# The order of loads, stores and transposes at the start of an attention kernel

**Profile.** How to read it: one execution, slowest core, us unless ns; L and a number is a source line. 1 busy time by engine, 2 the same in 40 slices (tenths; PEclk the granted TensorE clock), 3 DMA queues, 4 the chain that set the end, 5 groups by cost and what they waited for, 6 DMA issues and landing times.

```text
span 2505.1 us, 54200 instructions
## 1 busy us (share of the span) xinstructions
PE 2373.3 (95%) x20772; PEld 1525.8 (61%) x20772; DVE 2091.6 (83%) x3371; ACT 1828.3 (73%) x2836; POOL 639.7 (26%) x451
## 2 busy tenths in 40 slices
PE   5679898989899999999999999999999999999899
PEld 0345555555466666666666666666666666666678
DVE  6748888888878888888888888888888888888876
ACT  4457788888777787777777877877777777777732
POOL 0013333332322223233222232332222222222100
PEclk7799999999999999999999999999999999999999
DMA  9789899999999999999999999999998888888871
GB/s 384 205 238 222 179 190 188 194 181 213 188 210 178 208 190 191 192 186 227 195 219 193 197 187 199 192 183 217 210 184 170 180 166 161 176 160 173 174 191 51
DMA packets 1234656, 484.98 MB, mean 194 GB/s; under 512 B 1139552, under 2 KB 1197792, under 8 KB 1231968
## 3 DMA queue, kind: packets, MB, share of 16 engines
q1 hardware_dynamic: 1233248, 473.14, 90.0%
q10 hardware_dynamic: 1152, 8.39, 0.8%
HBM read 137.20 MB, written 56.66 MB: 77 GB/s over the span
## 4 chain that ended last, share of the span: by engine, by line
PE 61%; DVE 19%; issue 5%; SPq 5%; ACT 4%; DMA 2%; POOL 1%; ACTq 0%; POOLq 0%
PE proj L1022 30%; PE scores L964 10%; DVE neg L1550 8%; PE values L983 8%; PE proj L1047 8%; DVE p_pair L1559 6%; SPq L772 3%; ACT p_pair L1201 2%; DVE bias L1553 2%; PE proj L1052 1%; PE misc L1064 1%; ACT late L1193 1%; DMA w_sb<-w_dram 1%; PE values L998 1%; PE values L990 1%
## 5 line engine op out<-in xcount | busy, mean ns | idle before, releaser
L1022 PE MATMUL proj<-w_sb,xn_sb 128*128 128x384 f16 x6144 | 1038.4, 328 | 25.8 <-DMA w_sb<-w_dram 14.8
L1193 ACT ACTIVATE late<-scores,bias,l_scale 128x1024 f32<-128x1024 f32 x512 | 616.3, 1204 | 346.5 <-DVE bias L1553 327.7
L1022 PEld LDWEIGHTS proj<-w_sb,xn_sb 128*128 128x128 f16 x6144 | 588.5, 98 | 432.9 <-issue 30.1
L1559 DVE TENSOR_TENSOR p_pair<-late,p_pair 128x1024 f16<-128x1024 f32 x512 | 616.6, 1246 | 125.5 <-ACT p_pair L1201 125.5
L1550 DVE TENSOR_REDUCE neg<-scores 128x1 f32<-128x1024 f32 x512 | 623.6, 1218 | 112.6 <-PE scores L964 109.4
L1201 ACT ACTIVATE p_pair<-late 128x1024 f16<-128x1024 f32 x512 | 511.3, 1051 | 0.0
L964 PE MATMUL scores<-late 64*128 64x512 f16 x3072 | 380.5, 381 | 26.9 <-ACT late L1193 24.8
L983 PE MATMUL values<-pT,v_pair 128*64 128x256 f16 x6144 | 390.1, 277 | 14.7 <-ACT inv_row L1261 14.7
L983 PEld LDWEIGHTS values<-pT,v_pair 128*64 128x64 f16 x6144 | 319.3, 111 | 95.0 <-issue 71.4
L1466 POOL TENSOR_TENSOR rs<-ms,power 128x16 f32<-128x16 f32 x63 | 183.1, 2907 | 402.0 <-DVE ms L1573 401.7
L1047 PE MATMUL proj<-late,wo 128*128 128x256 f16 x2304 | 267.7, 273 | 1.7 <-issue 1.7
(11 more groups left out here) (181 smaller groups left out, 2025.2 us busy)
## 6 DMA issues: line engine op xcount, KB each, us to landing
w_sb<-w_dram SPq DMA_DIRECT2D x121, 384.0 KB, 4.1
o_dram<-oT_pair SPq DMA_DIRECT2D x124, 128.0 KB, 2.4
out<-late SPq DMA_DIRECT2D x54, 256.0 KB, 2.8
x_in<-in_x SPq DMA_DIRECT2D x25, 512.0 KB, 4.5
late<-in_x SPq DMA_DIRECT2D x25, 512.0 KB, 4.1
wq_raw<-in_L_cond_W_qkv SPq DMA_DIRECT2D x8, 1536.0 KB, 15.2
late<-o_dram SPq DMA_DIRECT2D x12, 1024.0 KB, 6.3
xn_dram<-late SPq DMA_DIRECT2D x21, 512.0 KB, 3.3
```

The lines of the kernel that those rows point to most:

```text
L1022: last = nc.tensor.matmul(proj[:, t % 2, 0:6 * DH], xn_sb[:, t, i * K + c, :], w_sb[:, c, j, :], start=(c == 0 and i == j == 0), stop=(c = ...
L1193: nc.scalar.activation(prob[:, h, :], scores[:, h, :], ACT.Exp, bias=bias[:, s:s + 1], scale=const["l_scale"][:, 0:1], accum_out=total[:, ...
L1559: nc.vector.tensor_tensor(p_pair[:, s % 4, 1, :], prob[:, h, :], p_pair[:, s % 4, 0, :], ALU.subtract).then_inc(lo_done, 1)
```

**Old kernel.**

- median of three runs: 2501.24 us
- the profiled execution's own time: 2506.95 us
- span of the profile: 2505.1 us
- TensorE busy (matmul): 2373.3 us, 95%
- VectorE, ScalarE, GpSimd busy: 83%, 73%, 26%
- mean granted clock of TensorE: 0.979
- first slice of 40 (62.6 us): TensorE, VectorE, ScalarE, DMA busy: 50%, 60%, 40%, 90% or more
- most later slices: TensorE busy, DMA busy: 90% or more, 80% or more
- chain of waits: TensorE, VectorE, issue, SyncE's queue, ScalarE, DMA: 61%, 19%, 5%, 5%, 4%, 2%

**Task.**

```python
def attention(x, emb, W_emb, b_emb, g_norm, W_qkv, g_q, g_k, W_out):     # emb is cond_2048, (4, 1, 1024)
    scale, shift = jnp.split(emb @ W_emb + b_emb, 2, axis=-1)             # W_emb (1024, 2048)
    xn = rms_norm(x, g_norm) * (1.0 + scale) + shift
    q, k, v = split_heads(xn @ W_qkv)                                     # W_qkv (1024, 3072)
    q, k = rms_norm(q, g_q), rms_norm(k, g_k)
    attn = softmax(q @ k.T * 64 ** -0.5)
    o = merge_heads(attn @ v)
    return o + o @ W_out

x = x + attention(x, cond_2048[:, None, :], ...)
out = x + causal_conv(x, cond_2048[:, None, :]) + b                       # 4 taps, depthwise
```

**Modification.** SyncE's queue in `prepare`: the eight x tiles are loaded behind all eight chunks of W_qkv (four of them stood between chunks 5, 6 and 7), and the stores of chunks 4, 5 and 1 to `w_dram` are issued there, between the copies of the first head pair's weights. SyncE's queue in `main`: no store stands between or right behind the eight tile transposes, and the load of the first tile of the next sequence is issued before the stores of chunks 2, 7 and 6. ScalarE's queue: each load of W_emb from the third on is issued one step earlier. TensorE: 26 instead of 14 dummy matmuls ahead of the first projection. Nothing that is computed changes.

```diff
--- before.py
+++ after.py
@@ -104,7 +104,7 @@
     B, N, D, K = dims(x, W_qkv)
     rows = B * K + 4 * K
     row_embb, row_g, row_cb = B * K, B * K + 2 * K, B * K + 3 * K
-    w0_in, wo = shared["w0_in"], const["wo"]
+    w0_in, wo_out, late_out, wo = shared["w0_in"], shared["wo_out"], shared["late_out"], const["wo"]
     with ExitStack() as ctx:
         def sb(name, shape, dt):
             return ctx.enter_context(nc.sbuf_tensor(name, shape, dt))
@@ -206,9 +206,9 @@
                 sp.dma_start(shared["w_sb"][:, c].rearrange("p s n -> p (s n)"),
                              pair_of(c)[:, 0].rearrange("p s n -> p (s n)")).then_inc(w0_in, 16)
 
-            def keep_wq(c):
+            def keep_wq(c, done):
                 sp.dma_start(w_dram[:, :, c].rearrange("h p s n -> p h (s n)"),
-                             pair_of(c).rearrange("p h s n -> p h (s n)")).then_inc(wq_out, 16)
+                             pair_of(c).rearrange("p h s n -> p h (s n)")).then_inc(done, 16)
 
             sp.dma_start(small[0:B * K, :], cond.rearrange("b (c p) -> (b c) p", p=P)).then_inc(small_in, 16)
             sp.dma_start(small[row_embb:row_g, :], b_emb.rearrange("(c p) -> c p", p=P)).then_inc(small_in, 16)
@@ -222,15 +222,17 @@
             for c in range(4, K):
                 load_wq(c)
                 first_w(c - 4)
-                if c in (5, 6):
-                    load_x(2 * c - 10)
-                    load_x(2 * c - 9)
-            for v in range(4, K):
+            for v in range(K):
                 load_x(v)
-            keep_wq(0)
-            keep_wq(3)
-            for c in range(4, K):
-                first_w(c)
+            keep_wq(0, wq_out)
+            keep_wq(3, wq_out)
+            first_w(4)
+            keep_wq(4, late_out[0])
+            first_w(5)
+            keep_wq(5, late_out[0])
+            first_w(6)
+            keep_wq(1, wo_out)
+            first_w(7)
             sp.wait_ge(wq_out, 32)
 
         @block.gpsimd
@@ -286,21 +288,20 @@
                     nc.scalar.activation(shared["rows"][:, i, k0 * P:k1 * P],
                                          ps_mod[:, i * D + k0 * P:i * D + k1 * P], ACT.Copy).then_inc(mod_cp, 1)
 
-            load_emb(0)
-            load_emb(1)
+            for c in range(3):
+                load_emb(c)
             high(0)
-            load_emb(2)
+            load_emb(3)
             wq_squares(1)
+            load_emb(4)
             high(1)
-            load_emb(3)
+            load_emb(5)
             high(2)
-            load_emb(4)
+            load_emb(6)
             wq_squares(3)
-            load_emb(5)
+            load_emb(7)
             high(3)
-            load_emb(6)
             high(4)
-            load_emb(7)
             wq_squares(5)
             high(5)
             act.wait_ge(emb_mm, K)
@@ -901,25 +902,11 @@
                             load_xn(u // K + 1, t)
 
             sp.dma_start(mod_dram.rearrange("b i k p -> (b i k) p"), shared["mod_rows"][:]).then_inc(mod_out, 16)
-            def keep_late(c):
-                sp.dma_start(w_dram[:, :, c].rearrange("h p s n -> p h (s n)"),
-                             late_chunk(late, c, K).rearrange("p h s n -> p h (s n)")
-                             ).then_inc(late_out[(c - FRONT) // 2], 16)
-
-            def keep_wo(c):
-                sp.dma_start(w_dram[:, :, c].rearrange("h p s n -> p h (s n)"),
-                             wo_chunk(const["wo"], c, K).rearrange("p h s n -> p h (s n)")).then_inc(wo_out, 16)
-
             def second_w(first, last, source):
                 sp.dma_start(w_sb[:, first:last], source).then_inc(w1_in, 16)
 
             for v in range(K):
                 transpose_x(v, first_pair[v % 4], xn_sb[:, v], xn_in[v])
-                if v == 1:
-                    keep_late(FRONT)
-                if v == 3:
-                    keep_late(FRONT + 1)
-            keep_wo(1)
             sp.wait_ge(qkv_mm, K)
             second_w(0, 1, w_dram[1, :, 0:1])
             second_w(1, 2, wo_chunk(const["wo"], 1, K)[:, 1:2])
@@ -929,10 +916,12 @@
             second_w(4, 6, w_dram[1, :, 4:6])
             for c in (6, 7):
                 second_w(c, c + 1, late_chunk(late, c, K)[:, 1:2])
-            keep_wo(2)
+            load_x(K)
+            sp.dma_start(w_dram[:, :, 2].rearrange("h p s n -> p h (s n)"),
+                         wo_chunk(const["wo"], 2, K).rearrange("p h s n -> p h (s n)")).then_inc(wo_out, 16)
             for c in (7, 6):
-                keep_late(c)
-            load_x(K)
+                sp.dma_start(w_dram[:, :, c].rearrange("h p s n -> p h (s n)"),
+                             late_chunk(late, c, K).rearrange("p h s n -> p h (s n)")).then_inc(late_out[1], 16)
             in_units(unit, sp, load_rows)
 
             for h in range(2):
@@ -1151,7 +1140,7 @@
                         stacks(w, 0, 0, misc[:], (qkv_ev, 0))
                         stacks(w, 0, 1, proj[:, 1, :], (qkv_ev, K * w + 8))
 
-            keep_clock(14)
+            keep_clock(26)
             for t in range(K):
                 project(0, t, 0, 4)
             stacks(0, 0, 0, misc[:], (qkv_ev, 0))
```

**Estimate beforehand.** Steady units were taken as bound by TensorE (95% busy) and untouched; gains come from the front, up to about 166 us, where each stage waits on the one before. 5 + 5 + 6 = 16 us gives 2485 us, range 2475 to 2497.

**Effect.** The edit hardly moved the run time (-0.27%).

The changed kernel takes 2492.73 us (median of 15 runs, 2487.21 to 2497.25) and the kernel before, measured beside it, 2498.58 us (15 runs, 2494.12 to 2502.47). The ratio is 0.9973 with a 95% interval of 0.9963 to 0.9983: a gain of 6 to 7 us (4 to 9 by the interval), about two fifths of the 16 us in the prediction, and just inside 0.3%.

A forecast was written before the change was run, and what follows sets the result against it.

The forecast's parts named there:

- The preparation, counted as 5 us: Preparation: VectorE's 6.85 us idle ahead of scale and shift shrinks as W_emb chunks come earlier; 5 us gained, between 0 and 9.
- the way to a slower kernel: Front: delayed W_qkv splits, stores holding weight copies and first transposes, and late rows give about 2510 us; chance of slower 0.05.
- The first projection, counted as 5 us: First projection: of TensorE's 7.7 us waiting for transposed tiles, 4 us go, and a full-clock first tile gives about 1.5 more.
- The further 1.5 us: First projection: the longer warm-up lets the first tile run at full clock, about 1.5 us.
- Unit 0, counted as 6 us of a 14.2 us wait: Start of unit 0: 12 us of ScalarE's x tile wait could go, but rows behind stores leave about 6 us gained.

**Why the prediction was wrong in its size.**

The forecast, faster, was right, but the gain is 6 to 7 us where I had counted 16, as 5 + 5 + 6 us for three stages, and where I had given 0.84 to more than 0.3%. That the time lay in the range (2475 to 2497) says little: the range was wide, and the kernel before had itself come out 2.7 us lower than the 2501.24 us from which I had subtracted. Main cause of the gain that there is: with no store between the eight tile transposes TensorE runs the first projection without its two later waits, 42.4 us from the begin of main to its end instead of 46.6. With this part put alone into the kernel before, it was again 42.4 us, and the kernel took 0.9983 of its time (0.9970 to 0.9995), about 4 us less (1.2 to 7.5 by the interval). The first x tile ahead of the stores adds 2 to 3 us, and it also keeps what the projection gained: without it, unit 0 took 1.5 to 3.8 us more than before from the end of the projection to its eighth pair of exponentials (84.4 us against 80.7 and 83.0), and with both it took 77.6 us. The preparation adds nothing, and that is about half of what the prediction had too much.

**The preparation, counted as 5 us, brought none.** I had looked at the chain of compute and at ScalarE's loads. There the forecast was right in kind: the work of VectorE ended 3.3 us earlier (85.5 instead of 88.8 us; 1.7 to 3.3 against the four traces with the old preparation), with the last chunk of W_qkv asked for 10 us later. The step that failed is one to which the sum gave nothing: the end of the preparation is also the end of SyncE's queue. That the stores moved forward would hold the copies of weights stood only in the way to a slower kernel. The change puts three stores of 1.5 MB into that queue, and behind a nearly idle stretch from 52 to 57 us the DMA engines were full until 93 us; the issue of the last copy of weights took 3.28 us where those early in the preparation took about 0.5, and main began at 89.8 us instead of 89.7 (88.0 to 89.7 in the four traces with the old preparation). With one of the three stores moved behind the tile transposes, that issue took 0.47 us and main began at 86.65 us, 3.15 us earlier, and all points up to the last pair of unit 0 came 2.8 to 3.2 us earlier. The Trainium skill, in "DMA: Bandwidth & Descriptors", section "Issuing engines are not separate DMA queues", says that transfers of scalar, sync and gpsimd all run on the same 16 DMA engines and interleave. The trace agrees: before the change, from 45 to 57 us, loads of W_emb on ScalarE's queue ran beside the transfers of SyncE's, and all together moved 413 to 438 GB/s; from 60 to 76 us, with over nine tenths of the bytes from SyncE's queue, it was 404 GB/s.

**The first projection, counted as 5 us, brought 4.2.** I had expected 4 us of waits for transposed tiles behind stores to go, and they went (1.18 + 2.83 us). The further 1.5 us, for a first tile at full clock after the longer warm-up, did not come. TensorE fell idle for 2.62 us between the 26 warm-up matmuls and the first tile, and from 99.4 to 103 us the granted clock was 0.55 (0.59 before the change), close to the lower level of 1.2 GHz. The kernel before with 14 warm-up matmuls and the stores moved took the same 42.4 us. In the trace with the rows of scale and shift ahead of the stores, which differs from the changed kernel only behind this stage, the warm-up happened to end at 98.3 us instead of 96.8. There TensorE idled 1.16 us, did the first two tiles in 7.97 us at a granted clock of 1.00, then waited 1.19 us for ScalarE to read the results, and came to 42.2 us from the begin of main, where the four other kernels with the stores moved came to 42.4 to 42.6. So a first tile at full clock was worth 0.1 to 0.4 us in this one trace. The Trainium skill, in "TensorE: Matmul & The Clock Gate", section "Part 1: The HAM clock gate", has the clock fall to 1.2 GHz when the engine was idle. These rows agree in kind: 0.55 behind 2.62 us of idle time, 1.00 behind 1.16 us.

**Unit 0, counted as 6 us of a 14.2 us wait, brought 2 to 3.** The mechanism was the forecast one: ScalarE's wait for the x tile fell from 14.20 to 1.44 us, and VectorE then stood 8.45 us for the rows of scale and shift, whose load takes 14.0 us behind the stores. The size was off. I let VectorE meet the rows at about 160 us instead of 166, but the rows, issued at 150.0 us and landing 11.5 us later, were there at 161.5 us, and they stay behind the same stores; that leaves 4.3 us and not 6. So it came out: the point where VectorE uses them moved from 165.8 to 157.4 us, and 4.2 of these 8.4 us are the projection's, counted already. The rows landed 24.8 us behind the end of the projection, against 25.1 before. Another 1.3 us went before the fourth pair of exponentials. From the end of the projection to that pair it is 44.2 us instead of 46.5 to 47.2. With the x tile first and nothing else changed it was 44.5 us.

**What lies under it.** The rows are only the next wait. With them ahead of the stores as well, the fourth pair of unit 0 came 7.2 us earlier than in the changed kernel, and the eighth 2.2 us later: TensorE waited 6.2 us for a transpose of probabilities and 4.0 us for the weights of the next head pair, and ran the 24 matmuls behind the second wait in 6.92 us instead of 4.06, at a granted clock of 0.58. The kernel took 0.9970 of the time before, much as with the change alone (0.9973). The DMA engines are full through unit 0 (busy share 1.09 and 1.08 in the changed kernel from 170 to 190 and from 190 to 215 us). When 2 MB of loads of W_out were moved from unit 0 to unit 1, 5.5 us of the loss came back, and the kernel ran in 0.9956 of the time before (0.9942 to 0.9971). Here, what order gained in the first half of unit 0 was kept only once transfers were taken out of the unit.

**The two traces mislead.** They differ by 15 us and the medians of 15 runs by 6. A second trace of the unchanged kernel ended 8 us ahead of the first. From the eighth pair of unit 0 to the end, eight traces took 2172.1 to 2177.7 us. Stage by stage, from the begin of main to the fourth pair, the front gives 4.2 + 2 to 3 us, which is close to the measured gain. To the eighth pair it is 7.2 to 9.6 us, where the times say 4 to 9; the two traces of before differ there by 2.4 us themselves.

**Left open.** The new order of the W_emb loads and of the x tiles was not run by itself, so how the 2 to 3 us in the compute of the preparation divide between them isn't known. The longer warm-up was not run by itself either. The wait for a transpose of probabilities (5.6 us with the rows ahead and W_out later) was not taken away, and whether the loads of W_out cost by their bytes or by their places in the queue is open.

**What to carry to other kernels.**

Before you move stores into a stretch that looks idle, add up the bytes that the DMA engines still have to move in it, and look at when the issuing queue ends: here the last of three stores made the issue behind it 2.8 us longer, and main began only when that was over. When a wait is taken away, ask what stands behind the same stores and is needed next, and take the moment when it lands from the trace. Compare traces stage by stage and take a second trace of the unchanged kernel, since a difference at the end of 2500 us can be twice the real gain.

**What the runs showed of the hardware that I had not expected.**

- The same copy of 192 KB took SyncE's queue about 0.5 us to issue early in the preparation and 3.3 to 5.8 us with large stores right ahead of it (four copies of the changed kernel). Two DMA transposes of probabilities, which take 4.4 to 7.4 us to issue in the later pairs of unit 0, took 13.48 us behind three stores, one of them 9.98 us alone.
- In the first projection an ordinary store between DMA transposes delays them. One of the eight transposes then took 9.5 us from issue to landing, and with the stores behind them none took over 5.6 us. TensorE's waits for transposed tiles add up to 6.5 to 7.7 us with two stores between (three traces), to 3.6 us without them and with the same warm-up, and to 1.2 to 2.6 us with the longer warm-up (four traces).
- With the begin of main held by SyncE's queue, it scattered by 0.9 us (88.94 to 89.80, three traces); held by the compute in the old preparation it scattered by 1.8 us (87.95 to 89.73, four traces).
